# States written straight into their histories in a four-layer recurrent kernel

## What was changed

The new state of each recurrence is written by VectorE (layer 0) or by ScalarE's tanh (layer 3) straight into its place in the history, and is read from there; z is read from its own tile. Tanh of c, both histories, z and the windows lie in one SBUF tile, so that one instruction can address two of them as a strided pair. The tile of o, 1, leak and gate moves from SBUF to PSUM. Histories are kept in the order of steps, and so is the output, which the host puts in order when it reads it. GpSimd and the output wait on the semaphores of the states themselves. The host's last transposition and the semaphores that go are not shown, nor are setup's counts.

```diff
         bias_s = sb("bias_rows", NA + NB, bf16)
         sel_s = sb("bias_pick", KT * J, bf16)
 
-        stage = sb("stage", 2 * PIECE)
-        z3 = stage[:, 0:2 * S * W1]
-        hist3 = stage[:, 2 * S * W1:4 * S * W1]
+        RINGC = 2 * S * W1
+        HIST0, HIST3, Z3, WIN0 = W1, W1 + RINGC, W1 + 2 * RINGC, W1 + 3 * RINGC
+        WIN = KT * (HALO + C)
+        stage = sb("stage", WIN0 + 2 * WIN)
+        tanhc = stage[:, 0:W1]
+        hist0, hist3, z3 = (stage[:, a:a + RINGC] for a in (HIST0, HIST3, Z3))
+        win = stage[:, WIN0:WIN0 + 2 * WIN]
         z3_s = sb("z3_split", 4 * S * W1, bf16)
         x_in = sb("x_in", KT * C)
         x_s = sb("x_split", 4 * KT * C, bf16)
         x_res = sb("x_res", KT * C)
-        hist0 = sb("h_history", 2 * KT * C)
-        WIN = KT * (HALO + C)
-        win = stage[:, 4 * S * W1:4 * S * W1 + 2 * WIN]
         conv = sb("conv", KT * C)
         conv_s = [sb(f"conv_{p}", KT * C, bf16) for p in ("hi", "lo")]
         win_s = conv_s
...
         stats = sb("ln_stats", 16, parts=B)
         ae = conv
         hid = x2
-        r1, r2 = x_res, hist0
+        r1, r2 = x_res, stage[:, 2 * PIECE + KT * P:2 * PIECE + KT * P + NA + NB]
         w2_s = [conv_s, x2_s]
         hid_s = v_s[0][:, 0:2 * W1]
-        lrt = hist0
+        lrt = stage[:, 2 * PIECE:2 * PIECE + KT * P]
 
         def pb(name):
             return ctx.enter_context(nc.psum_tensor(name, [P, 512], f32))
 
         p_a, p_b, p_c, p_m0, p_m1, p_p = (pb(n) for n in ("p_fig", "p_og", "p_conv", "p_m0", "p_m1", "p_proj"))
         p_m = [p_m0, p_m1]
-        p_hx, p_cpg = pb("p_tanhc_h_h3_z"), pb("p_c_pre_g")
-        hx, cpg = p_hx[:, 0:4 * W1], p_cpg[:, 0:3 * W1]
+        p_ol, p_cpg = pb("p_o_one_leak_gate"), pb("p_c_pre_g")
+        og, cpg = p_ol[:, 0:4 * W1], p_cpg[:, 0:3 * W1]
 
         small_in, piece_in = sem("small_in"), [sem("piece_in_even"), sem("piece_in_odd")]
         piece_hi, piece_split = sem("piece_hi"), sem("piece_split")
...
 
             return t[:, :].rearrange("p (x w) -> p x w", x=n)
 
-        def step_cols(t, q, s):
-
-            return t[:, q * KT * C:(q + 1) * KT * C].rearrange("p (k c) -> p k c", k=KT)[:, :, s * B:(s + 1) * B]
+        def slot_at(first, q, t):
+            return first + (q * S + t) * W1
+
+        def pair(a, b):
+
+            return stage[:, a:2 * b - a].rearrange("p (x w) -> p x w", x=2)[:, :, 0:W1]
+
+        def parts_at(a, b, lo, hi):
+
+            if hi - lo == 2:
+                return pair(a, b)
+            at = b if lo else a
+            return stage[:, at:at + W1].rearrange("p (x w) -> p x w", x=1)
 
         def tile(t, k):
             return t[:, k * C:(k + 1) * C]
...
             def window(c, p, k):
 
                 if k == 0:
-                    pool.wait_ge(h_kept, S * c)
+                    pool.wait_ge(h_f32, S * c)
                     pool.wait_ge(res_loaded, 16 * c)
                     if not (isinstance(c, int) and c == 1):
                         pool.wait_ge(halo_moved, c)
-                hist = hist0[:, (1 - p) * KT * C + k * C:(1 - p) * KT * C + (k + 1) * C]
-                nc.gpsimd.tensor_tensor(win_of(1 - p)[:, k, HALO:HALO + C], tile(x_res, k), hist,
-                                        ALU.add).then_inc(win_done, 1)
+                by_time = lambda t: t.rearrange("p (t b) -> p t b", b=B)
+                nc.gpsimd.tensor_tensor(by_time(win_of(1 - p)[:, k, HALO:HALO + C]), by_time(tile(x_res, k)),
+                                        by_step(hist0, 1 - p)[:, k], ALU.add).then_inc(win_done, 1)
 
             def conv_low(c, half):
                 pool.wait_ge(conv_hi, c - 1)
...
 
             def output(c, p, s, half):
                 if half == 0:
-                    pool.wait_ge(h3_kept, S * (c - 3) + (1 if has_l3(c, LAG) else 0))
-                k = slice(2 * half, 2 * half + 2)
-                out = hist3[:, p * S * W1:(p + 1) * S * W1].rearrange("p (k t b) -> p k t b", k=KT, b=B)[:, k]
-                nc.gpsimd.tensor_tensor(out, by_step(z3, p)[:, k], out, ALU.add).then_inc(out_done, 1)
+                    last = S * c + LAG - (0 if has_l3(c, LAG) else 1)
+                    pool.wait_ge(h_split, 2 * last + 4)
+                cols = slice(p * S * W1 + half * HALF, p * S * W1 + (half + 1) * HALF)
+                nc.gpsimd.tensor_tensor(hist3[:, cols], z3[:, cols], hist3[:, cols], ALU.add).then_inc(out_done, 1)
 
             def body(c, p):
                 for s in range(S):
...
                     nc.scalar.activation(cpg[:, 2 * W1:3 * W1], gsa[:, 2 * W1:3 * W1], ACT.Tanh).then_inc(g_tanh, 1)
                 if l0 or l3:
                     act.wait_ge(b_sum, n + 1)
-                    og_v, hx_v = parts_of(og, 4), parts_of(hx, 4)
+                    og_v = parts_of(og, 4)
                     x = slice(0 if l0 else 3, 4 if l3 else 1, 3)
                     src = gsb[:, 0 if l0 else W1:2 * W1 if l3 else W1].rearrange("p (x w) -> p x w", w=W1)
                     nc.scalar.activation(og_v[:, x], src, ACT.Sigmoid).then_inc(og_sig, 1)
-                if has_l3(*after(c, p, s)[::2]):
-                    cn, pn, sn = after(c, p, s)
-                    if l3:
-                        act.wait_ge(hlgz_done, g3 + 1)
-                    q, t = l3_at(pn, sn)
-                    if t == 0:
-                        act.wait_ge(x3_done, KT * (cn - 2))
-                    zat = (q * S + t) * W1
-                    nc.scalar.activation(hx[:, 3 * W1:4 * W1], z3[:, zat:zat + W1], ACT.Copy).then_inc(z_taken, 1)
-                if l0 or l3:
+                    q, t = l3_at(p, s)
+                    if l3 and t == 0 and not (isinstance(c, int) and c < 5):
+                        act.wait_ge(out_stored, 16 * (c - 4))
                     act.wait_ge(cp_new, n + 1)
-                    x = slice(0 if l0 else 2, 3 if l3 else 1, 2)
                     src = cpg[:, 0 if l0 else W1:2 * W1 if l3 else W1].rearrange("p (x w) -> p x w", w=W1)
-                    nc.scalar.activation(hx_v[:, x], src, ACT.Tanh).then_inc(cp_tanh, 1)
-                if l0 or l3:
-                    act.wait_ge(h_split, 2 * n + 4)
-                if l0:
-                    nc.scalar.activation(step_cols(hist0, p, s), kb(hx, W1), ACT.Copy).then_inc(h_kept, 1)
-                if l3:
-                    q, t = l3_at(p, s)
-                    if t == 0 and not (isinstance(c, int) and c < 5):
-                        act.wait_ge(out_stored, 16 * (c - 4))
-                    nc.scalar.activation(step_cols(hist3, q, t), kb(hx, 2 * W1), ACT.Copy).then_inc(h3_kept, 1)
+                    nc.scalar.activation(parts_at(0, slot_at(HIST3, q, t), 0 if l0 else 1, 2 if l3 else 1), src,
+                                         ACT.Tanh).then_inc(cp_tanh, 1)
 
             def z_high(c, d, q, ot):
                 act.wait_ge(x3_done, KT * (c - 2 - d) + ot + 1)
...
                 if t >= 1:
                     low_rank_tile(t - 1)
             low_rank_tile(2 * KT - 1)
+            dve.wait_ge(setup_pe, PE_HIDDEN + 1)
             setup(nc.vector.memset(win_of(1)[:, :, C:C + HALO], 0.0))
-            dve.wait_ge(setup_pe, PE_HIDDEN + 1)
+            setup(nc.vector.tensor_copy(hist3[:, (2 * S - 1) * W1:2 * S * W1], par("cond")))
             setup(nc.vector.tensor_copy(lrb[0][:, :], p_p[:, :]))
             settled()
             setup(tt(lrb[1][:, :], p_p[:, :], lrb[0][:, :], ALU.subtract))
...
                 n = S * c + s
                 g3 = S * (c - 3) + s - LAG
                 l0, l3 = has_l0(c), has_l3(c, s)
-                og_v, hx_v, mm_v = parts_of(og, 4), parts_of(hx, 4), parts_of(mm_, 4)
+                og_v, mm_v = parts_of(og, 4), parts_of(mm_, 4)
                 lo, hi = (0 if l0 else 1), (2 if l3 else 1)
+                q, t = l3_at(p, s)
+                h0_at, h3_at, z_at = slot_at(HIST0, p, s), slot_at(HIST3, q, t), slot_at(Z3, q, t)
+                h3_old = slot_at(HIST3, q if t else 1 - q, (t - 1) % S)
                 if l0:
                     dve.wait_ge(a_mm, n + 1)
                     nc.vector.transpose(tza[:, :], p_a[:, 0:NA]).then_inc(a_turn, 1)
...
                     tt(mm_v[:, 0:3:2], parts_of(fi, 2), parts_of(cpg, 3)[:, 0:3:2], ALU.mult).then_inc(fcig_done, 1)
                 if l3:
                     dve.wait_ge(og_sig, n + 1)
-                    dve.wait_ge(z_taken, g3 + 1)
-                    tt(mm_v[:, 1:4:2], og_v[:, 2:4], hx_v[:, 2:4], ALU.mult).then_inc(hlgz_done, 1)
+                    if t == 0:
+                        dve.wait_ge(x3_done, KT * (c - 2))
+                    tt(mm_v[:, 1:4:2], og_v[:, 2:4], pair(h3_old, z_at), ALU.mult).then_inc(hlgz_done, 1)
                     dve.wait_ge(hlgz_done, g3 + 1)
                 if l0:
                     dve.wait_ge(fcig_done, n + 1)
...
                 if l0 or l3:
                     dve.wait_ge(og_sig, n + 1)
                     dve.wait_ge(cp_tanh, n + 1)
-                    x = slice(2 * lo, 2 * hi - 1, 2)
```

(20 more changed lines are left out.)

## The program it belongs to

```python
def _L0_cond_ref(x, h0, Wx, Wh, b):              # LSTM
    def step(carry, xw_t):
        prev_h, prev_c = carry
        a = xw_t + prev_h @ Wh
        i = jax.nn.sigmoid(a[:, :Hdim])
        f = jax.nn.sigmoid(a[:, Hdim:2 * Hdim])
        o = jax.nn.sigmoid(a[:, 2 * Hdim:3 * Hdim])
        g = jnp.tanh(a[:, 3 * Hdim:])
        next_c = f * prev_c + i * g
        next_h = o * jnp.tanh(next_c)
        return ((next_h, next_c), next_h)
...
def _L3_cond_ref(h_t, z, W, b, alpha):           # leaky gated recurrence
    leak = 1.0 - alpha
    def step(h, z_t):
        gate = jax.nn.sigmoid(h @ Wh.T + z_t @ Wz.T + b)
        h_new = jnp.tanh(h * leak + gate * z_t)
        return (h_new, h_new)
...
x = x + _L0_cond_ref(x, cond_1024, ...)          # 512 steps of the LSTM
x = x + _L1_cond_ref(x, cond_1024[:, None, :], ...)  # 16-tap conv, projections, diagonal scan
x = x + _L2_cond_ref(x, cond_1024, ...)          # per-sample low-rank + shared matrix
x = x + _L3_cond_ref(cond_1024, x, ...)          # 512 steps; z is the x that goes in
```

## Baseline

| | |
|---|---|
| time, median of 3 | 3532.81 us (3530.97 to 3536.91) |
| profiled execution, its own time | 3529.09 us |
| span of the profile | 3527.0 us |
| busy PE (TensorE) / DVE (VectorE) | 3089.0 us (88%) / 2430.6 us (69%) |
| busy ACT (ScalarE) / POOL (GpSimd) | 1621.4 us (46%) / 1253.6 us (36%) |
| chain that ended last | PE 69%, DVE 15%, issue 8%, ACT 5%, DMA 1% |
| granted TensorE clock, 190 to 3460 us | 0.98 of full |
| granted TensorE clock, 3460 us to the end | 0.50 of full |

### Its profile

The page is one execution under the profiler, slowest core; times in us unless marked ns, Lnnn a source line. Parts: engine busy times, 40 slices in busy tenths (PEclk is TensorE's granted clock), DMA queues, the critical chain, the costliest instruction groups (busy, mean ns, idle before and its releaser), DMA issues.

```text
span 3527.0 us, 238430 instructions
## 1 busy us (share of the span) xinstructions
PE 3089.0 (88%) x106692; PEld 2345.0 (66%) x106692; DVE 2430.6 (69%) x7154; ACT 1621.4 (46%) x5248; POOL 1253.6 (36%) x1542
## 2 busy tenths in 40 slices
PE   1599999999989999998998989899898998989876
PEld 1466677776767767676776767676676766767654
DVE  5677777776766767677776767677676776767764
ACT  4335454444444444444444444444444444444542
POOL 0024444333433333343343334334333433333430
PEclk9999999999999999999999999999999999999975
DMA  7300000000000000000000000000000000000000
GB/s 260 125 16 21 12 21 23 17 23 23 23 17 22 17 17 22 23 23 17 22 17 17 23 23 23 17 22 17 17 22 23 21 18 17 23 17 23 16 15 15
DMA packets 17569, 99.82 MB, mean 28 GB/s; under 512 B 1840, under 2 KB 1840, under 8 KB 14528
## 3 DMA queue, kind: packets, MB, share of 16 engines
q1 hardware_dynamic: 16448, 83.58, 6.9%
HBM read 66.80 MB, written 16.78 MB: 24 GB/s over the span
## 4 chain that ended last, share of the span: by engine, by line
PE 69%; DVE 15%; issue 8%; ACT 5%; DMA 1%; DVEq 0%; POOL 0%; POOLq 0%; SPq 0%; ACTq 0%
PE p_fig L655 15%; PE p_fig L690 9%; PE p_fig L695 8%; PE p_m L724 6%; PE p_og L710 6%; PE p_og L667 5%; PE p_og L676 5%; PE p_og L701 5%; PE p_proj L599 4%; DVE gates_turned L1006 2%; PE p_fig L650 2%; DMA stage<-pieces_dram 1%; DVE o_gate_turned L1012 1%; PE p_m L599 1%; DVE states_split L1035 1%
## 5 line engine op out<-in xcount | busy, mean ns | idle before, releaser
L354 POOL TENSOR_TENSOR conv<-conv,conv_products 128x256 f32<-128x256 f32 x960 | 704.4, 748 | 1348.5 <-DVE o_gate_sums L1015 1253.9
L1006 DVE STREAM_TRANSPOSE gates_turned<-p_fig 128x384 f32<-128x384 f32 x512 | 296.9, 580 | 430.1 <-PE p_fig L695 429.9
L503 ACT ACTIVATE sig_f_i<-fig_sums 128x128 f32<-128x128 f32 x512 | 158.5, 309 | 758.8 <-DVE fig_sums L1009 755.9
L690 PE MATMUL p_fig<-wh_lo,states_split 128*32 128x384 bf16 x8192 | 430.7, 329 | 58.5 <-issue 30.2
L655 PE MATMUL p_fig<-wx_hi,x_split 128*32 128x384 bf16 x8208 | 451.2, 328 | 10.2 <-issue 10.1
L695 PE MATMUL p_fig<-wh_hi,states_split 128*32 128x384 bf16 x8192 | 436.2, 330 | 26.9 <-issue 26.9
L655 PE MATMUL p_fig<-wx_lo,x_split 128*32 128x384 bf16 x8208 | 445.3, 329 | 15.7 <-issue 15.5
L493 ACT ACTIVATE conv_products<-stage,small_params 128x256 f32<-128x256 f32 x960 | 422.7, 504 | 0.0
L894 DVE SCALAR_TENSOR_TENSOR p_conv<-stage,small_params,p_conv 128x256 f32<-128x256 f32 x896 | 402.9, 478 | 0.0
L528 ACT ACTIVATE h_history<-p_tanhc_h_h_z 128x64 f32<-128x64 f32 x512 | 114.8, 224 | 492.5 <-DVE states_split L1042 492.5
L655 PEld LDWEIGHTS p_fig<-wx_hi,x_split 128*32 128x32 bf16 x8208 | 239.7, 97 | 128.4 <-issue 31.4
(11 more groups left out here) (169 smaller groups left out, 6877.3 us busy)
## 6 DMA issues: line engine op xcount, KB each, us to landing
stage<-pieces_dram SPq DMA_DIRECT2D x15, 2048.0 KB, 7.9
x_in<-xT_dram SPq DMA_DIRECT2D x34, 512.0 KB, 3.7
x_res<-xT_dram SPq DMA_DIRECT2D x32, 512.0 KB, 3.6
out_dram<-stage SPq DMA_DIRECT2D x32, 512.0 KB, 3.2
small_params<-small_dram SPq DMA_DIRECT2D x1, 685.5 KB, 3.9
conv_products<-cond_dram SPq DMA_DIRECT2D x1, 32.0 KB, 4.3
```

The costliest lines, as they stand in the source:

```text
L354: nc.gpsimd.tensor_tensor(t, t, prod[:, (n % RING) * C:(n % RING + 1) * C], ALU.add).then_inc(conv_add, 1)
L690: mm(rows(p_a, j, 0, NA), hs[:, k * HS:k * HS + 2 * B], gates(wh, 1, k, j, 0, NA), start=False, stop=False, skip_group_check=True)
L1006: nc.vector.transpose(tza[:, :], p_a[:, 0:NA]).then_inc(a_turn, 1)
```

## Expected

TensorE's matmuls were taken as the limit in most steps, the serial VectorE and ScalarE chain in a few of each chunk of sixteen. 3532.8 - (11 + 5 + 4) gave about 3514 us, 8 times in 10 between 3490 and 3540 us.

## On the chip

The kernel needs nearly the same time, 0.37% more.

The kernel after takes 3547.75 us (median of 19 runs, 3534.64 to 3563.07), the kernel before on the same chip 3536.76 us (20 runs, 3520.66 to 3548.47). The ratio is 1.0037, 95% interval 1.0023 to 1.005: slower by 0.4%.

The account below looks back on a forecast made before the run.

Parts of the forecast that it names:

- VectorE's own operations keep their number, and I expect their prices to stay.: On VectorE, in the serial chain: same number of operations at unchanged prices, so no term in the forecast.
- The sum: The forecast's total over the kernel: 3532.8 - (11 + 5 + 4), about 3514 us.
- the rival for a slower kernel: Low-half subtraction reading two SBUF operands: 0.1 us more in each of 512 steps, 3584 us at worst; chance of slower 0.15.
- a quarter of its price showing: Low-half subtraction: if a quarter of the 0.1 us more a step is not hidden, 3545 us.
- its own terms: Gains taken from 3532.8 us: 11 us from ScalarE's copies, 5 and 4 us from the gate activation writing PSUM.
- ScalarE's copies: Three copies leave each step, ScalarE's work beside the recurrence starts 1.4 us sooner: 0.2 to 0.5 us a chunk, some 11 us.
- TensorE's wait for the states, 24.8 us: At TensorE: it waited only 24.8 us for the states, so part of the gain meets a still busy TensorE.
- The sigmoid that writes PSUM: Gate activation, 256 to 209 ns, 0.05 us a step: 5 us in one-recurrence steps, 4 us in chain-bound steps.

## Afterwards

### Why the prediction was wrong

**The main cause of the outcome.** The kernel became 0.4% slower because the subtraction that makes the low halves of the states now reads both operands from SBUF, where before it read the state from PSUM, and GpSimd reads SBUF at the same time. The subtraction takes 0.82 us beside one of GpSimd's f32 additions and 0.29 us without; its mean rose from 291 to 567 ns. With this one operand back in PSUM (the pre-activations in place of the states, so with other low halves) the kernel after ran at 0.9996 of the kernel before, against 1.0037 with it in SBUF, though these two ratios were not measured on the same chip. With this one operand in SBUF (the products in place of the states) the kernel before ran at 1.0089, both timed on one chip. TensorE's second round of state products waits for these halves: 51.6 us of its weight loads, 1.6 us before.

**"VectorE's own operations keep their number, and I expect their prices to stay."** This step failed. The sum left the subtraction at its 291 ns, and only the rival for a slower kernel, with a chance of 0.15, gave it a price: a flat 0.1 us a step, because both operands would lie in SBUF. It cost 0.28 us on the mean. The rival named the pair of SBUF operands, but not what makes it dear: GpSimd, which the prediction doesn't mention. Without GpSimd beside it the subtraction with two SBUF operands takes 0.29 us, as before. Whenever GpSimd was running, 317 times in 458, it finished 0.14 to 0.15 us after GpSimd's instruction had ended, and in 202 of these that instruction was an addition of 0.73 us which had just begun. The sign was in the trace of the kernel before: the sum before the tanh, whose mean of 335 ns the rival went by, takes 0.30 us alone and was held up by GpSimd 286 times in 458. Its place counted as well: the subtraction is the last link before TensorE. The measured loss of 11 us (3536.76 to 3547.75) is near the 13 us that the rival gave for a quarter of its price showing, but by luck: that price was nearly three times too small.

The forecast of 3514 us also doesn't quite follow from its own terms, which give 3532.8 - 20 = 3512.8 us.

**ScalarE's copies.** That their removal would free ScalarE was right: ScalarE stopped being late (VectorE's wait for its tanh fell from 26.1 to 2.8 us), and from step 3 to 4 of a chunk the median distance fell from 6.71 to 5.36 us. The prediction took 0.2 to 0.5 us a chunk for it, some 11 us or 0.3%. This term did not show: with the subtraction on a PSUM operand, so without its loss, the kernel ran at 0.9996 (0.9985 to 1.0007) of the kernel before, and of the 1.35 us that step 3 to 4 gained, the next step gave 1.09 us back. The prediction also read TensorE's wait for the states, 24.8 us, from the matmuls alone; the weight loads of the same line waited 46.5 us for the same instruction.

**The sigmoid that writes PSUM.** 256 to 227 ns at 64 columns and 309 to 282 ns at 128, so 0.03 us and not the 0.05 us that I took. The prediction left out the opposite move: the last tanh of the step now writes SBUF in place of PSUM, 262 to 277 ns at 128 columns. Its 9 us for the sigmoid were never measured by themselves.

```profile
L510 ACT ACTIVATE o_one_leak_gate<-o_gate_sums 128x128 f32<-128x128 f32 x458 | 141.6, 309 | 151.7 <-DVE o_gate_sums L1015 151.7
...
L524 ACT ACTIVATE p_tanhc_h_h_z<-p_c_pre_g 128x128 f32<-128x128 f32 x458 | 120.0, 262 | 63.7 <-DVE p_c_pre_g L1028 10.6
```

```profile
L520 ACT ACTIVATE p_o_one_leak_gate<-o_gate_sums 128x128 f32<-128x128 f32 x458 | 129.0, 282 | 158.6 <-DVE o_gate_sums L1012 158.4
...
L526 ACT ACTIVATE stage<-p_c_pre_g 128x128 f32<-128x128 f32 x458 | 127.0, 277 | 366.4 <-DVE p_c_pre_g L1026 366.4
```

The first two lines are of the kernel before, the last two of the kernel after. The chain gained more than the 0.03 us: the product of gate and z starts 0.12 us sooner. The other 0.09 us lie between the end of the sigmoid and the start of the product, 0.12 us before and 0.03 us after. The wait for the copy of z, which went with the change, stood there, but the copy itself had ended at least 2.5 us earlier in every step, so the product did not wait for it; what took the 0.09 us was not isolated. Where GpSimd is in its first addition, the sum behind the product still ends 1.12 us after the gate sums, as before, so in 286 of 458 steps nothing of the gain was left, again by two SBUF operands beside GpSimd (335 to 403 ns on the mean).

**What swallowed the rest is open.** With GpSimd's additions cut to 8 columns in both kernels, so that neither the sum nor the subtraction is held up, the one with the change and a PSUM operand ran at 1.0014 and the one without the change at 0.9978 of the kernel before. So the lost gain is not explained by these two collisions. In those traces TensorE's weight loads wait 36 us less for VectorE and 41 us more for nothing that the profile shows. Over the six kernels in which I compared these waits, more waiting for VectorE goes, with one exchange of neighbours, with less "issue": TensorE appears to have a second limit close beneath the chain, which takes over when the chain gets shorter; that is an inference from these sums. What this limit is, and where the last 0.36% between those two kernels goes, was not isolated. The other parts of the change (histories in the order of steps, GpSimd's windows and output that read them so, the other semaphores) were not put back one by one.

### What to carry to other kernels

Before a tile moves from PSUM to SBUF, list for each VectorE instruction that reads it where the other operand lies, and look up in the timeline what GpSimd runs at that moment: here a pair of SBUF operands was as cheap as one in PSUM until a GpSimd instruction that reads SBUF overlapped, and then it lasted until that instruction had ended. Price it by what its neighbour has left to run, above all if TensorE waits for its result. And a shorter dependency chain need not end the kernel sooner; look whether "issue" time stands behind the waits that are to go.

### What the runs showed of the hardware that was not expected

- A VectorE instruction with two SBUF operands doesn't slow down beside GpSimd by a rate, it waits. The subtraction of 0.29 us ended 0.14 to 0.15 us after the end of the GpSimd instruction under way, whether that was an f32 addition (202 cases, mean 0.82 us) or a subtraction to bf16 that had run for 0.8 to 0.9 of its 1.16 us (115 cases, 0.43 to 0.50 us). The sum before the tanh (0.30 us alone) was held up 315 times in the same trace and ended 0.15 to 0.16 us after. One bf16 case, GpSimd and then VectorE, in the timeline of the kernel after:

```profile
1945.71 2.32 POOL L345 TENSOR_TENSOR conv_lo<-stage,conv_hi 128x512 bf16<-128x512 f32 x2 [0.23 <-DVE p_c_pre_g L1026]
```

```profile
1946.60 0.42 DVE L1039 TENSOR_TENSOR states_split<-stage,states_split 128x128 bf16<-128x128 f32 x1
```

The two take 1.16 us each, the first ends at 1946.87, and the subtraction at 1947.02. The Trainium skill, page "SBUF — State Buffer", section "SBUF: two separate sides", describes an exclusive lock held for a whole instruction, and not a division of bandwidth; these times agree with it for VectorE, which waited the instruction out. No run here was made to show GpSimd waiting for VectorE.
- The same arithmetic holds for other shapes: an instruction that is held up ends with its neighbour's end, plus what it takes alone, less some 0.14 us. For an instruction of 0.22 us alone that was 0.08 us after (the narrow subtraction, 32 cases), for the gate sum of 0.36 us 0.21 us after (144 cases, with GpSimd's piece moved behind the split), for the scan of 0.67 us 0.54 us after (30 cases, in the kernel before). So the scan's mean went with where GpSimd's addition lay: 1014 ns in the kernel before, 1193 ns in the kernel after, and 676 ns in the kernel after with GpSimd's piece moved, where the addition started 0.2 to 0.3 us after the scan and did not hold it up.
- Starting GpSimd's second piece some 1.2 us later in each step, with nothing changed on the other engines, cost 1% (1.0096) in the kernel before. The gate sum at the head of the next step went from 358 to 509 ns there; whether that is all of the 1% was not isolated.
